# One more channel pair's convolution on TensorE in sequences 1, 3, 5 and 6 of an adaptive-norm, ternary-FFN and expert kernel

## The chip, the cores and the metric

The kernel runs on one core of a Trainium2 chip. The metric is the device time in microseconds (us) of one execution. Before the change three runs took 376.02, 379.48 and 379.63 us (median 379.48). Engines are named PE (TensorE), DVE (VectorE), ACT (ScalarE), POOL (GpSimd) and SP (SyncE, used here for loads).

## The reference

Two layers run over x of 8 sequences x 256 tokens x 256 features. Only the first layer's feed-forward part is touched by the change:

```python
def depthwise_conv1d(x_bcl, w, b):
    y = jax.lax.conv_general_dilated(x_bcl, w, window_strides=(1,), padding=[(1, 1)],
        dimension_numbers=('NCH', 'OIH', 'NCH'), feature_group_count=x_bcl.shape[1])
    return y + b[None, :, None]
# _L0_ffn_ref; bit_linear = int8-like tokens times ternary weights
h = bit_linear(x, w1)                      # 256 -> 1024 channels
h = depthwise_conv1d(h.transpose(0, 2, 1), conv_w, conv_b)   # 3 taps along the tokens
h = h.transpose(0, 2, 1)
h = jax.nn.silu(h)
return bit_linear(h, w2)                   # 1024 -> 256
# the layers
x = x + _L0_ffn_ref(_L0_cond_ref(x, itok_B_0_8, ...), ...)
x = x + _L1_ffn_ref(_L1_cond_ref(x, itok_B_0_6, ...), ...)   # 16 experts, 4 per token
```

`_L0_cond_ref` and `_L1_cond_ref` are adapters chosen per sequence (two small matmuls, a residual and a layer norm). `_L1_ffn_ref` routes every token to 4 of 16 experts.

## The kernel before

The first half of the span (to about 200 us) is a software pipeline over the 8 sequences. Each engine has its own list of stages, written out by hand in a loop over i, and executes them strictly in that order; a stage of sequence b is called with i minus a fixed number. Semaphores with counted values link the engines. The second half runs the experts over tiles of 128 tokens, which come back from memory where POOL's indirect DMAs put them (`send`, line 506). POOL can send a group of sequences only when the router has placed its tokens; the sequences are routed in groups (0 to 2, 3 to 4, 5 to 6, and 7).

Within a sequence the 1024 channels are handled as four pairs p of 2 x 128 channels, numbered m = 4 b + p. For each pair:

- PE `up_pair` (line 603) writes the pair into one of two PSUM tiles, `p_pair[m % 2]`;
- DVE `dequant_pair` (line 1136) multiplies it by the token scales into `gb[m % 2]`;
- for pairs 0, 1, 2 ACT `conv_centre` (line 875, two activations) writes bias and middle tap into `cb`, DVE `conv_sides` (lines 1147 and 1152, two operations each) adds the outer taps, and ACT `silu` (line 895, one activation of 512 columns) reads `cb`;
- for pair 3 (`PE_PAIRS`) PE `conv_pair` (line 614) multiplies `gb` by diagonal matrices, six fp32 matmuls into the same `p_pair` tile, and ACT `silu` (line 892, two activations) reads that tile with the bias. The next `up_pair` into this tile waits for this activation.

The other stages named below, with their lines: on PE `adapter0_quant` 582, `token_scales` 590, `hidden_by_token` 629, `adapter1_in` 655, `adapter0_hidden` 565, `adapter1_hidden` 663, `quant_by_channel` 636, `adapter1_out` 671 and 672, `adapter0_out` 573 and 574, `ffn_out` 643, `logits` 689, `places` 706 to 715; on ACT `adapter0_integers` 916 (writes qT), `token_scales` 856 (writes deq_bc), `adapter1_x` 856 (writes x1T), `hidden_round` 931 (writes zb), `scores` 965; on DVE `adapter1_stats` 1087 (reads what `adapter1_out` wrote, writes bn_c), `adapter0_stats` 1087 (bn_a), `hidden_scales` 1161, `hidden_residual` 1167, and `choose` 1202 to 1260, the routing of a whole group in one piece.

At the start POOL multiplies the identity by the convolution's weights to make the diagonal matrices (line 467), and later computes the layer norm's reciprocal roots (line 485), which DVE waits for.

Of the kernel before, what the change touches and what calls it, by code (L numbers as in the profile page):

```python
# [23 lines left out]
def build(nc, x, xT, id0, id1, l0_w1, l0_b1, l0_w2b2, l0_gamma, l0_beta, w1T, conv, w2T,  # L24
# [6 lines left out]
    NB, S, D = x.shape  # L31
# [8 lines left out]
    NP = FC // 2  # L40
# [6 lines left out]
    GT = max(TB * (hi - lo) for lo, hi in ROUTE)  # L47

    PE_PAIRS = (3,)  # L50
    RT = 8
    assert A1 == P and HI == P and TB == 2 and DK == 2 and ROUTE[-1][1] == NB

# [8 lines left out]
    with ExitStack() as ctx:  # L62
# [225 lines left out]
        def run(stage, b, *part):  # L288
            if 0 <= b < NB:
                stage(b, *part)  # L290
# [3 lines left out]
                if b == hi - 1:  # L294
                    stage(h, *part)

        def side_pairs(m):
            side = [p for p in range(NP) if p not in PE_PAIRS]
            return m // NP * len(side) + sum(p <= m % NP for p in side)

        def pe_pairs(m):
            return m + 1 - side_pairs(m)

        def tiles_of(h):
            return TB * ROUTE[h][0], TB * ROUTE[h][1]
# [131 lines left out]
        def _(pool):  # L437
# [25 lines left out]
            pool.wait_ge(s_conv_w, 16)  # L463
            for n, p in enumerate(PE_PAIRS):
                for c in range(2):
# [83 lines left out]
        def _(pe):  # L549
# [43 lines left out]
            def up_pair(b, p):  # L593
                m = NP * b + p
                if p == 0:
                    pe.wait_ge(s_tern, 1)
                    pe.wait_ge(s_qT, b + 1)
                if m >= 2:
                    pe.wait_ge(s_silu if (m - 2) % NP in PE_PAIRS else s_g, m - 1)
                for c in range(2):  # L600
                    ch = (2 * p + c) * P
                    for k in range(DK):
                        ins = pe.matmul(p_pair[m % 2][:, c * S:(c + 1) * S], ternary1[:, k, ch:ch + P],  # L603
                                        qT[b % 2][:, k, :], start=k == 0, stop=k == DK - 1)
                ins.then_inc(s_h, 1)

            def conv_pair(b, p):
                m = NP * b + p
                if b == 0:
                    pe.wait_ge(s_diag, len(PE_PAIRS) * 6)  # L610
                pe.wait_ge(s_g, m + 1)
                for c in range(2):
                    for k in range(3):
                        ins = pe.matmul(p_pair[m % 2][:, c * S:(c + 1) * S], diag[:, PE_PAIRS.index(p), c, k, :],  # L614
                                        gb[m % 2][:, c, k:k + S], start=k == 0, stop=k == 2)
                ins.then_inc(s_conv, 1)
# [118 lines left out]
            for i in range(3, NB + 4):  # L735
                run(adapter0_out, i - 1)
                run(ffn_out, i - 4, 0)
                run(quant_by_channel, i - 4, 1)
                run(conv_pair, i - 3, 3)
                if i - 6 < ROUTE[EARLY_GROUPS - 1][1]:  # L740
                    run_group(places, i - 6)
                run(normed_by_width, i - 5)
                run(ffn_out, i - 4, 1)
                run(up_pair, i - 2, 1)
                run(logits, i - 5)
                run(hidden_by_token, i - 3, 0)
                run(up_pair, i - 2, 2)
                run(adapter0_quant, i - 1)
                run(hidden_by_token, i - 3, 1)
                run(token_scales, i - 1)  # L750
                run(adapter1_in, i - 4)
                run(up_pair, i - 2, 3)
                run(adapter0_hidden, i)
                run(adapter1_hidden, i - 4)
                run(quant_by_channel, i - 3, 0)
                run(adapter1_out, i - 4)
                run(up_pair, i - 1, 0)
# [96 lines left out]
        def _(act):  # L854
# [10 lines left out]

            def conv_centre(b, p):
                m = NP * b + p
                act.wait_ge(s_g, m + 1)
                if b == 0:
                    act.wait_ge(s_conv_w, 16)  # L870
                if m >= 2:
                    act.wait_ge(s_silu, m - 1)
                for c in range(2):
                    ch = 2 * p + c
                    ins = act.activation(cb[m % 2][:, c, :], gb[m % 2][:, c, 1:S + 1], ACT.Identity,  # L875
                                         bias=convs[:, ch, 3:4], scale=convs[:, ch, 1:2])
                ins.then_inc(s_c0, 1)

            def silu(b, p):
                m = NP * b + p  # L880
                if p in PE_PAIRS:
                    act.wait_ge(s_conv, pe_pairs(m))
                else:
                    act.wait_ge(s_tap, side_pairs(m))
                if p == 0 and b >= 2:
                    act.wait_ge(s_sT, TB * (b - 1))
                if b == 1:
                    act.wait_ge(s_tern, 2)
                if p in PE_PAIRS:
                    for c in range(2):  # L890
                        ch = 2 * p + c
                        ins = act.activation(sbuf_s[b % 2][:, ch, :], p_pair[m % 2][:, c * S:(c + 1) * S], ACT.Silu,  # L892
                                             bias=convs[:, ch, 3:4])
                else:
                    ins = act.activation(sbuf_s[b % 2][:, 2 * p:2 * p + 2, :], cb[m % 2][:], ACT.Silu)  # L895
                ins.then_inc(s_silu, 1)
# [113 lines left out]
            for i in range(2, NB + 3):  # L1010
                run(conv_centre, i - 2, 2)
                run(adapter0_relu, i)
                run(hidden_integers, i - 3, 0)
                run(hidden_round, i - 3, 1)
                run(normed_rows, i - 5, 0)
                run(normed_rows, i - 5, 1)
                run(silu, i - 2, 1)
                if i == 2:
                    weight_integers(1, w2f, ternary2)
                run(hidden_integers, i - 3, 1)  # L1020
                run(silu, i - 2, 2)
                run(silu, i - 2, 3)
                run(normed_by_width, i - 4)
                run(conv_centre, i - 1, 0)
                run(adapter0_round, i)
                run(conv_centre, i - 1, 1)
                run(adapter0_integers, i)
                run_group(scores, i - 4)
                run(silu, i - 1, 0)
                run(token_scales, i)  # L1030
                run(adapter1_x, i - 3)
                run(hidden_round, i - 2, 0)
                run(adapter1_relu, i - 3)
# [25 lines left out]
        def _(dve):  # L1059
# [64 lines left out]
            def dequant_pair(b, p):  # L1124
                m = NP * b + p
# [2 lines left out]
                    dve.wait_ge(s_const, N_CONST)  # L1128
                if m % NP == 0:
                    dve.wait_ge(s_deq, b + 1)  # L1130
                if m >= 2 and (m - 2) % NP in PE_PAIRS:
                    dve.wait_ge(s_conv, pe_pairs(m - 2))
                elif m >= 2:
                    dve.wait_ge(s_c0, side_pairs(m - 2))
                    dve.wait_ge(s_tap, side_pairs(m - 2))
# [3 lines left out]

            def conv_sides(b, p):  # L1140
                m = NP * b + p
                dve.wait_ge(s_c0, side_pairs(m))
                dve.wait_ge(s_g, m + 1)
                marks = []
# [385 lines left out]
```

## Time and profile before

| | us |
|---|---|
| runs | 376.02, 379.48, 379.63 |
| profiled execution, device time | 376.68 |
| its span (first to last instruction) | 374.8 |
| PE busy | 315.4 (84%) |
| PE weight load (PEld) busy | 251.8 (67%) |
| DVE busy | 274.2 (73%) |
| ACT busy | 202.7 (54%) |
| POOL busy | 179.8 (48%) |
| mean granted TensorE clock, share of full | 0.935 |

The chain of work that ended last is by engine DVE 38%, PE 33%, issue 10%, POOL 8%, DMA 6%, ACT 2%. In the first half it runs almost wholly on DVE, in the second on PE.

How to read the rows further down: a row of the timeline gives start and length in us, engine, line, operation, output and inputs, how many instructions it merges, and in square brackets how long the engine had stood idle and what released it.
### The profile page before, as it was taken

To read this page: it belongs to the slowest core of one execution; us is meant where nothing else is said; L and a number is where in the kernel's file an instruction comes from. 1 tells how busy PE (TensorE), PEld (TensorE's weight loads), DVE (VectorE), ACT (ScalarE), POOL (GpSimd) and SP (SyncE) were. 2 spreads that over 40 slices of the span, in tenths; PEclk is the share of its full clock that TensorE was granted. 3 is DMA by queue.
4 is the path that set the end of the run, shared out by engine and by line. 5 is a ranking of instruction groups with operands and counts; after the bars stand their busy time and mean duration, and the time that the engine had idled before them with its cause. 6 is when DMAs were issued, how large, how long until landed. Compare 5 with 4: busy or idle time off the path is not lost.

```text
span 374.8 us, 7219 instructions
## 1 busy us (share of the span) xinstructions
PE 315.4 (84%) x1793; PEld 251.8 (67%) x1793; DVE 274.2 (73%) x913; ACT 202.7 (54%) x403; POOL 179.8 (48%) x223
## 2 busy tenths in 40 slices
PE   0851979999999767997596478999999999999995
PEld 0430658787979556886485356878888888888732
DVE  1377699999999999989965845783465556555695
ACT  1245787858787954899326337655544343434301
POOL 3420001131313014778477627777777777776630
PEclk9985799999999995998978969999999999999999
DMA  7723566545766302434172275797965554679697
GB/s 259 165 60 84 141 89 216 149 167 133 211 133 209 36 0 60 125 91 136 42 149 106 73 198 156 231 233 201 296 195 170 149 156 136 199 216 373 212 366 245
DMA packets 56119, 61.52 MB, mean 164 GB/s; under 512 B 10754, under 2 KB 51213, under 8 KB 56080
## 3 DMA queue, kind: packets, MB, share of 16 engines
q1 hardware_dynamic: 46400, 40.78, 41.2%
q0 software_dynamic: 6864, 16.86, 12.6%
q10 hardware_dynamic: 2816, 3.42, 2.7%
q8 instruction: 16, 0.26, 0.3%
q14 instruction: 23, 0.19, 0.2%
HBM read 39.85 MB, written 23.15 MB: 168 GB/s over the span
## 4 chain that ended last, share of the span: by engine, by line
DVE 38%; PE 33%; issue 10%; POOL 8%; DMA 6%; ACT 2%; SPq 2%; DVEq 0%; POOLq 0%; ACTq 0%
PE p_tok L778 13%; PE p_tok L800 6%; DVE cb L1147 5%; DVE q L1161 5%; POOL done L539 5%; DVE gb L1136 4%; DVE cb L1152 4%; PE p_pair L769 3%; DMA rows<-done 2%; DVE ya L1099 2%; POOL sent L506 2%; DVE ya L1095 2%; DMA w2b<-in_l_w2b 2%; DVE bn_a L1087 2%; DVE q L1121 1%
## 5 line engine op out<-in xcount | busy, mean ns | idle before, releaser
L778 PE MATMUL p_tok<-gate_up,x1T 128*128 x316 | 82.6, 384 | 0.0
L506 POOL DMA_INDIRECT sent<-rows,dest x64 | 64.1, 1002 | 27.8 <-issue 18.0
L1369 DVE SCALAR_TENSOR_TENSOR ya<-zk,act,p_tok 128x128 f32<-128x128 f32 x79 | 27.4, 347 | 50.6 <-ACT zk L977 50.1
L778 PEld LDWEIGHTS p_tok<-gate_up,x1T 128*128 128x128 f32 x316 | 54.7, 193 | 4.9 <-issue 0.6
L800 PE MATMUL p_tok<-down,za 128*128 x158 | 48.0, 387 | 0.1
L856 ACT ACTIVATE x1T<-p_pair 128x256 f32<-128x256 f32 x79 | 30.2, 382 | 32.7 <-PE p_pair L769 32.6
L977 ACT ACTIVATE zk<-p_tok 128x128 f32<-128x128 f32 x79 | 21.9, 278 | 35.8 <-PE p_tok L778 35.8
L539 POOL DMA_INDIRECT done<-zb,home x31 | 31.1, 1004 | 10.9 <-issue 4.6
L769 PE MATMUL p_pair<-ident,act 128*128 128x128 f32 x158 | 30.9, 279 | 5.5 <-DMA act<-sent 5.5
L769 PEld LDWEIGHTS p_pair<-ident,act 128*128 128x128 f32 x158 | 22.4, 145 | 13.4 <-issue 5.8
L875 ACT ACTIVATE cb<-gb,convs 128x256 f32<-128x256 f32 x48 | 26.1, 593 | 5.2 <-DVE gb L1136 4.9
L800 PEld LDWEIGHTS p_tok<-down,za 128*128 128x128 f32 x158 | 23.8, 191 | 6.6 <-issue 0.7
L485 POOL TENSOR_SCALAR rstd_c<-mv_c 128x2 f32<-128x2 f32 x8 | 2.6, 322 | 50.9 <-DVE mv_c L1090 50.9
L485 POOL TENSOR_SCALAR rstd_a<-mv_a 128x2 f32<-128x2 f32 x8 | 2.6, 330 | 48.6 <-DVE mv_a L1090 48.6
L1136 DVE TENSOR_TENSOR gb<-p_pair,deq_bc 128x512 f32<-128x512 f32 x32 | 21.7, 678 | 5.6 <-PE p_pair L603 5.6
L1147 DVE SCALAR_TENSOR_TENSOR cb<-gb,convs,cb 128x256 f32<-128x256 f32 x48 | 23.1, 521 | 0.0
L603 PE MATMUL p_pair<-qT,ternary 128*128 128x256 bf16 x128 | 21.8, 303 | 1.0 <-ACT act L892 0.9
L1152 DVE SCALAR_TENSOR_TENSOR cb<-gb,convs,cb 128x256 f32<-128x256 f32 x48 | 22.4, 506 | 0.0
L614 PE MATMUL p_pair<-gb,diag 128*128 128x256 f32 x96 | 22.1, 379 | 0.0
L494 POOL TENSOR_TENSOR x1b<-xs,bup 128x256 f32<-128x256 f32 x16 | 12.7, 817 | 18.7 <-DVE xs L1167 18.5
L895 ACT ACTIVATE act<-cb 128x512 f32<-128x512 f32 x24 | 15.0, 626 | 10.5 <-DVE cb L1152 10.3
L1161 DVE TENSOR_REDUCE q<-p_tok 128x1 f32<-128x1024 f32 x16 | 19.4, 1212 | 1.6 <-PE p_tok L629 1.6
(244 smaller groups left out, 734.4 us busy)
## 6 DMA issues: line engine op xcount, KB each, us to landing
act<-sent SPq DMA_DIRECT2D x79, 129.0 KB, 2.3
gate_up<-in_gate_upT SPq DMA_DIRECT2D x4, 1024.0 KB, 7.7
rows<-done SPq DMA_DIRECT2D x8, 512.0 KB, 7.5
sent<-pad SPq DMA_DIRECT2D x17, 129.0 KB
ga<-in_l_gamma SPq DMA_DIRECT2D x16, 128.0 KB, 4.1
be<-in_l_beta SPq DMA_DIRECT2D x16, 128.0 KB, 5.4
down<-in_downT SPq DMA_DIRECT2D x4, 512.0 KB, 8.7
xTb<-in_xT SPq DMA_DIRECT2D x7, 256.0 KB, 3.1
```

What stands on the lines that cost most here:

```text
L506: pool.indirect_dma_start(out=sent[:, :], in_=rows[:, t % RT, c, :], in_offset=None, out_offset=bass.IndirectOffsetOnAxis(ap=dest[:, t, c: ...
L539: pool.indirect_dma_start(out=done[:, :], in_=yr[n % YR], in_offset=None, out_offset=bass.IndirectOffsetOnAxis(ap=home[:, n % YR:n % YR + ...
L769: ins = pe.transpose(p_pair[n % 2][:, k * P:(k + 1) * P], xr[n % XR][:, k * P:(k + 1) * P], ident[:])
L778: ins = pe.matmul(p_tok[:, n % 2 * 512:n % 2 * 512 + 2 * HI], xTe[n % 2][:, k, :], gate_up[:, bass.ds(e, 1), k, :], start=k == 0, stop=k = ...
L800: pe.matmul(y_place(n), hTe[n % 2], down[:, bass.ds(e, 1), :], start=True, stop=True).then_inc(e_y, 1)
L856: return act.activation(o, i_, ACT.Copy)
L875: ins = act.activation(cb[m % 2][:, c, :], gb[m % 2][:, c, 1:S + 1], ACT.Identity, bias=convs[:, ch, 3:4], scale=convs[:, ch, 1:2])
L1136: dve.tensor_tensor(gb[m % 2][:, :, 1:S + 1], p_pair[m % 2][:, :].rearrange("p (c t) -> p c t", c=2), deq_bc[b % 2][:].rearrange("p (a t) ...
L1147: marks.append(mark(dve.scalar_tensor_tensor(cb[m % 2][:, c, :], gb[m % 2][:, c, 0:S], convs[:, ch, 0:1], cb[m % 2][:, c, :], ALU.mult, AL ...
L1152: ins = dve.scalar_tensor_tensor(cb[m % 2][:, c, :], gb[m % 2][:, c, 2:S + 2], convs[:, ch, 2:3], cb[m % 2][:, c, :], ALU.mult, ALU.add)
L1161: link(dve.tensor_reduce(q[:, 0, :], p_tok[:, j * F:(j + 1) * F], AX_X, ALU.max, apply_absolute_value=True))
L1369: dve.scalar_tensor_tensor(he[n % 2], sg[n % 2], xr[n % XR][:, D + 1:D + 2], p_tok[:, n % 2 * 512 + HI:n % 2 * 512 + 2 * HI], ALU.mult, AL ...
```

## The change

For (b, 1) with b in 1, 3, 5, 6 the convolution leaves ACT (`conv_centre`) and DVE (`conv_sides`) and becomes a `conv_pair` on PE, in the loop step of `up_pair(b, 2)`, right behind it. ACT's `silu(b, 1)` for these reads PSUM with two activations instead of one from `cb`, and is called a loop step earlier, behind `token_scales(b + 1)`. The helpers that count semaphore values (`side_pairs`, `pe_pairs`) go by the new set. The diagonal matrices are made for two pairs, so POOL issues 12 multiplications at the start instead of 6.

```diff
-    PE_PAIRS = (3,)
+    PE_PAIRS = (1, 3)
+    PE_CONV = {(b, 3) for b in range(NB)} | {(b, 1) for b in (1, 3, 5, 6)}
...
+        def on_pe(m):
+            return (m // NP, m % NP) in PE_CONV
...
                 if m >= 2:
-                    pe.wait_ge(s_silu if (m - 2) % NP in PE_PAIRS else s_g, m - 1)
+                    pe.wait_ge(s_silu if on_pe(m - 2) else s_g, m - 1)
...
             def conv_pair(b, p):
                 m = NP * b + p
+                if not on_pe(m):
+                    return
...
                 run(up_pair, i - 2, 2)
+                run(conv_pair, i - 2, 1)
                 run(adapter0_quant, i - 1)
...
             def conv_centre(b, p):
                 m = NP * b + p
+                if on_pe(m):
+                    return
...
-                run(silu, i - 2, 1)
+                if (i - 2, 1) not in PE_CONV:
+                    run(silu, i - 2, 1)
...
                 run(silu, i - 1, 0)
                 run(token_scales, i)
+                if (i - 1, 1) in PE_CONV:
+                    silu(i - 1, 1)
                 run(adapter1_x, i - 3)
...
             def conv_sides(b, p):
                 m = NP * b + p
+                if on_pe(m):
+                    return
```

On PE, in the step that holds `up_pair(3, 2)`, this stands before (the two L603 rows are `up_pair` of pairs 2 and 3; lines of the old kernel):

```order
L629 MATMUL p_tok<-ident,act 128x128 x8
L603 MATMUL p_pair<-qT,ternary 128x256 x4
L582 MATMUL p_a<-ident,za 128x128 x4
L629 MATMUL p_tok<-ident,act 128x128 x8
L590 MATMUL p_a<-ident,q 128x128 x2
L655 MATMUL p_c<-ident,xs 128x128 x4
L603 MATMUL p_pair<-qT,ternary 128x256 x4
L565 MATMUL p_a<-xTb,w1b 64x256 x2
```

And after the change, at the same place (lines are those of the new kernel, 3 to 5 higher: L606 is `up_pair`, L619 `conv_pair`, L585 `adapter0_quant`):

```order
L634 MATMUL p_tok<-ident,act 128x128 x8
L606 MATMUL p_pair<-qT,ternary 128x256 x4
L619 MATMUL p_pair<-gb,diag 128x256 x6
L585 MATMUL p_a<-ident,za 128x128 x4
L634 MATMUL p_tok<-ident,act 128x128 x8
L593 MATMUL p_a<-ident,q 128x128 x2
L660 MATMUL p_c<-ident,xs 128x128 x4
L606 MATMUL p_pair<-qT,ternary 128x256 x4
L568 MATMUL p_a<-xTb,w1b 64x256 x2
```

Six fp32 matmuls stand ahead of `adapter0_quant` and all that follows it. The second `up_pair` row (pair 3) now waits for `silu` of pair 1.

On ACT, in the step in which the first group's `scores` is computed (sequence 5's pair 0 is activated here), this stands before (L875 is `conv_centre(5, 1)`, L916 `adapter0_integers`, L895 `silu(5, 0)`, the L856 rows are `token_scales` and `adapter1_x`):

```order
L875 ACTIVATE cb<-gb,convs 128x256 x2
L916 ACTIVATE qT<-p_a 128x512
L965 ACT_TABLE_LOAD
L965 ACTIVATE score<-lg 128x96
L895 ACT_TABLE_LOAD
L895 ACTIVATE act<-cb 128x512
L856 ACTIVATE deq_bc<-p_a 128x256
L856 ACTIVATE x1T<-p_c 128x512
```

And after, in the same step (L924 is `adapter0_integers`, L900 `silu(5, 1)`):

```order
L924 ACTIVATE qT<-p_a 128x512
L973 ACT_TABLE_LOAD
L973 ACTIVATE score<-lg 128x96
L903 ACT_TABLE_LOAD
L903 ACTIVATE act<-cb 128x512
L862 ACTIVATE deq_bc<-p_a 128x256
L900 ACTIVATE act<-p_pair,convs 128x256 x2
L862 ACTIVATE x1T<-p_c 128x512
```

`conv_centre(5, 1)` is gone, and `silu(5, 1)` stands behind both table loads, between `token_scales` and `adapter1_x`.

## Rows read from the trace of the kernel before

**Rows 1.** Window table: PE, PEld, DVE, ACT, POOL busy, then clock, DMA share, GB/s

```profile
98.37:116.72 18.35, 17.92 (x124) 15.18 (x122) 17.97 (x49) 15.04 (x25) 3.68 (x6) 1.00 0.67 186
116.72:145.44 28.72, 20.91 (x141) 17.20 (x140) 27.58 (x98) 19.64 (x33) 3.68 (x6) 0.93 0.16 30
```

**Rows 2.** The page's costliest groups: busy us, mean ns, idle before

```profile
L1147 DVE SCALAR_TENSOR_TENSOR cb<-gb,convs,cb 128x256 f32<-128x256 f32 x48 | 23.1, 521 | 0.0
...
L1152 DVE SCALAR_TENSOR_TENSOR cb<-gb,convs,cb 128x256 f32<-128x256 f32 x48 | 22.4, 506 | 0.0
L614 PE MATMUL p_pair<-gb,diag 128*128 128x256 f32 x96 | 22.1, 379 | 0.0
```

**Rows 3.** Timeline, DVE, end of a steady step, sequence 4 (start, us)

```profile
106.70 0.87 DVE L1147 SCALAR_TENSOR_TENSOR cb<-gb,convs,cb 128x256 f32<-128x256 f32 x2
...
108.28 1.22 DVE L1161 TENSOR_REDUCE q<-p_tok 128x1 f32<-128x1024 f32 x1
...
109.92 0.67 DVE L1136 TENSOR_TENSOR gb<-p_pair,deq_bc 128x512 f32<-128x512 f32 x1
...
110.51 0.75 DVE L1087 BATCH_NORM_STATS2 bn_c<-p_c 128x6 f32<-128x256 f32 x2
```

**Rows 4.** Timeline, PE, the same step

```profile
101.90 0.60 PE L603 MATMUL p_pair<-qT,ternary 128*128 128x256 bf16 x4
...
102.34 0.64 PE L582 MATMUL p_a<-ident,za 128*128 128x128 f32 x4
...
109.85 0.59 PE L672 MATMUL p_c<-wup,zk 128*128 128x256 f32 x2
```

**Rows 5.** Timeline, ACT, the same step

```profile
98.64 0.84 ACT L892 ACTIVATE act<-p_pair,convs 128x256 f32<-128x256 f32 x2 [1.05 <-PE p_pair L614]
...
103.34 0.57 ACT L916 ACTIVATE qT<-p_a 128x512 bf16<-128x512 f32 x1
...
104.49 0.63 ACT L895 ACTIVATE act<-cb 128x512 f32<-128x512 f32 x1 [0.58 <-DVE cb L1152]
...
105.03 0.37 ACT L856 ACTIVATE deq_bc<-p_a 128x256 f32<-128x256 f32 x1
```

**Rows 6.** Timeline, PE and DVE, around sequence 1

```profile
50.80 0.66 PE L582 MATMUL p_a<-ident,za 128*128 128x128 f32 x4 [0.80 <-ACT za L909]
...
59.74 2.76 PE L614 MATMUL p_pair<-gb,diag 128*128 128x256 f32 x12
...
63.43 0.61 PE L603 MATMUL p_pair<-qT,ternary 128*128 128x256 bf16 x4
...
65.01 0.68 DVE L1136 TENSOR_TENSOR gb<-p_pair,deq_bc 128x512 f32<-128x512 f32 x1
```

**Rows 7.** Timeline, PE, ACT and DVE, around sequence 5

```profile
120.70 0.64 PE L582 MATMUL p_a<-ident,za 128*128 128x128 f32 x4
...
122.29 1.28 ACT L965 ACT_TABLE_LOAD   x1
...
128.28 0.67 DVE L1136 TENSOR_TENSOR gb<-p_pair,deq_bc 128x512 f32<-128x512 f32 x1
```

**Rows 8.** Timeline, PE and DVE, around sequence 6

```profile
141.57 0.24 PE L706 MATMUL p_tok<-mask_b,before 128*128 128x96 bf16 x1 [4.12 <-DVE xs L1167]
...
150.81 1.06 PE L582 MATMUL p_a<-ident,za 128*128 128x128 f32 x4
...
158.12 0.75 DVE L1087 BATCH_NORM_STATS2 bn_c<-p_c 128x6 f32<-128x256 f32 x2
```

**Rows 9.** Window table again, two stretches before and after the clock rises

```profile
148.00:150.00 2.00, 2.00 (x11) 1.94 (x12) 1.96 (x7) 1.34 (x3) 1.39 (x3) 0.50 0.74 141
...
151.00:152.00 1.00, 1.00 (x8) 1.00 (x7) 1.00 (x3) 0.10 (x1) 1.00 (x2) 0.62 0.49 66
```

**Rows 10.** Timeline, POOL, at the start

```profile
8.72 3.52 POOL L467 TENSOR_SCALAR diag<-ident,convs 128x128 f32<-128x128 f32 x6 [4.72 <-DMA convs<-in_conv]
...
18.11 1.10 POOL L485 TENSOR_SCALAR rstd_a<-mv_a 128x2 f32<-128x2 f32 x1 [4.93 <-DVE mv_a L1090]
```

More of the change, by code:

```diff
@@ L295, in run_group, with pe_pairs @@
                     stage(h, *part)
+        def on_pe(m):
+            return (m // NP, m % NP) in PE_CONV
+        def pe_pairs(m):
+            return sum(on_pe(n) for n in range(m + 1))
         def side_pairs(m):
[L298 to L302, printed above, removed]
+            return m + 1 - pe_pairs(m)
         def tiles_of(h):
@@ L880, in silu @@
                 m = NP * b + p
-                if p in PE_PAIRS:
+                if on_pe(m):
                     act.wait_ge(s_conv, pe_pairs(m))
@@ L888, in silu @@
                     act.wait_ge(s_tern, 2)
-                if p in PE_PAIRS:
+                if on_pe(m):
                     for c in range(2):
@@ L1130, in dequant_pair @@
                     dve.wait_ge(s_deq, b + 1)
-                if m >= 2 and (m - 2) % NP in PE_PAIRS:
+                if m >= 2 and on_pe(m - 2):
                     dve.wait_ge(s_conv, pe_pairs(m - 2))
@@ L1141, in conv_sides @@
                 m = NP * b + p
+                if on_pe(m):
+                    return
                 dve.wait_ge(s_c0, side_pairs(m))
```

## The prediction

> **What bounds the kernel now.** I read first where the chain of work that ended last runs: DVE in the first half, PE in the second. The change touches the first half only, so next come the window tables of its steps. In a steady step, where all stages of four sequences are under way, the period is 18.35 us, DVE is busy for 17.97 and PE for 17.92 [rows 1]. Both are full. A busy share of PE is modelled, so I then read the starts of its rows in the timeline: a group of four fp32 transposes starts 0.44 us after the `up_pair` ahead of it [rows 4], with no idle time between, and the step has only small waits of this kind (18.35 - 17.92 = 0.43 us by the window). The third view is who waits for whom at the end of the step: `adapter1_out` ends at 109.85 + 0.59 = 110.44, and DVE, with no idle time, starts reading its result at 110.51 [rows 3, 4]. PE's slack to DVE there is 0.07 us. The two engines are critical together, and a move of work from the one to the other pays only where the receiver has a hole.
>
> **What is removed.** `conv_sides` are four DVE operations of 521 and 506 ns [rows 2], 2.05 us by their lengths. They overlap: the pair starts at 106.70 and the next operation at 108.28 [rows 3]. So DVE gets 1.58 us back per sequence, 6.3 us in all. ACT loses two activations of `conv_centre`, and its `silu` becomes two of together 0.84 us in place of one of 0.63 [rows 5]. ACT is the third engine, and its busy time (15.04 of 18.35 [rows 1]) hides this; what counts on ACT is the order.
>
> **What is added on PE.** One `conv_pair` is 12 instructions. The group of line 614 takes 2.76 us in the timeline including its tail [rows 6], and I take 2.6 for the time until the next group can start. All of it lies ahead of `adapter0_quant`, and behind that in the same list are `token_scales`, `adapter1_in`, `up_pair(b, 3)`, `adapter1_hidden`, `adapter1_out`. Besides, `up_pair(b, 3)` now waits for `silu(b, 1)`, which on ACT stands behind `adapter0_integers`, `silu(b, 0)` and `token_scales`.
>
> **Sequence 3 (steady step), worked on the times of the like step of sequence 4.** `conv_pair` starts at 102.35 when `gb` is ready, and ends at 104.95; `adapter0_quant` starts then instead of at 102.34. ACT's qT moves from 103.34 to 105.6, `silu(b, 0)` to 106.1, deq_bc to 106.8 [rows 5], `silu(b, 1)` runs from 107.05 to 107.9. PE waits for it 0.9 us; in exchange the small waits of PE for ACT behind the old `adapter0_quant` fall away, so I keep 2.5 to 2.6 as the net delay. `up_pair(b, 3)` ends at 108.55, DVE is ready for it at 109.92 - 1.58 = 108.3. Until here DVE has gained 1.4 us. But `adapter1_out` ends at about 113.0 in place of 110.44, and DVE reads it at once: 110.51 becomes 113.05. DVE stands idle 3.9 us, and the step is **2.5 us longer**. Nothing gives it back in the next step, since DVE has no hole and PE reached it with 0.07 us to spare.
>
> **Sequence 1.** The pipeline is not yet full, and PE waits 0.80 us for za at this place [rows 6]. I follow the list as above: `conv_pair(1, 1)` runs from 50.4 to 53.0, the waits take up a little, and `conv_pair(1, 3)` starts 2.5 us late, at 62.2. Then `silu(1, 3)` and `up_pair(2, 1)` are 2.5 late (63.43 becomes 65.95 [rows 6]), and that ends at 66.55 where DVE wanted it at 65.01: **1.6 us longer**. DVE's gain is inside this difference.
>
> **Sequence 5.** Its step holds the first `scores`, with two table loads of 1.28 us around it on ACT [rows 7]. Before, qT was done ahead of them, and PE found `up_pair(5, 3)` free to run. Now `adapter0_quant` starts at 123.3 instead of 120.70, qT at 123.95, the table loads and the scores take until 127.4, `silu(5, 0)`, deq_bc and `silu(5, 1)` until 129.0. `up_pair(5, 3)` ends at 129.65, and DVE's `dequant_pair(5, 3)`, before at 128.28 [rows 7], starts at 129.7: **1.4 us longer** instead of 1.6 shorter. What PE is late beyond this (about 3 us) is hidden: behind `dequant_pair(5, 3)` DVE routes a whole group, and the step is 28.72 us with PE busy for 20.91 [rows 1].
>
> **Sequence 6.** Its `conv_pair` follows that hole. PE idled 4.12 us ahead of `places` [rows 8], and then the granted clock is 0.50 (1.2 GHz) until it rises between 151 and 152 [rows 9]. `adapter0_quant` stands at 150.81 [rows 8], so the first 0.8 us of `conv_pair` would be at the low clock and it ends at 153.8, 3.0 us later. Along the same path as for sequence 3 `adapter1_out` ends at 161.2, and DVE's read moves from 158.12 [rows 8] to 161.25: **3.1 us longer**. Two bounds, since the trace of before cannot show the clock of the new schedule: at full clock from the start `conv_pair` waits only for `gb` and the step is 1.3 longer; at the low clock throughout it takes 5.2, and the step is 5.3 longer.
>
> **At the start** POOL makes 12 diagonal products instead of 6. Six took 3.52 us, and POOL then stood idle 4.93 before DVE's first statistics [rows 10]; six more fit into that idle time with 1.4 us left. Cost 0; if DVE's statistics came earlier by more than that, each microsecond would count.
>
> **The sum** is 1.6 + 2.5 + 1.4 + 3.1 = 8.6 us. The expert half starts when POOL has sent its rows, and POOL waits for the last statistics of the pipeline, so the whole of it goes on to the end. Against the profiled execution (376.68 us, span 374.8) it gives 385.3. The three runs lie at two levels, 376.0 and 379.5; the profile belongs to the lower. On the median it would be 388.1. I take the middle, 386.7 us.
>
> **A rule weighed.** The Trainium skill ("Perfetto Trace Analysis", Identifying the Most-Contended Engine) says to improve the engine most in contention, and that for TensorE the weight loads' busy share tells more than the matmuls'. By that rule DVE is the engine to relieve, and PEld is at 15.18 of 18.35 us [rows 1], so 2.5 more would fit. The sum by it is the relief alone, 370.4 us. The starts in [rows 4] speak against it: they follow each other without gaps.
>
> **The rivals.**
> - *DVE's relief is the whole story (faster).* PE catches up inside each step, and 6.3 us come back: 370.4 us. For it: DVE is on the chain nearly everywhere, PEld is not full. Against it: the 0.07 us between `adapter1_out` and its reader. It decides if PE could run `conv_pair` in less than 1.6 us of net delay. 0.1.
> - *The lateness is absorbed (no change).* Sequence 1 and 5 gain up to 1.6 each because ACT comes in time (no wait of `up_pair(b, 3)`), sequences 3 and 6 lose 2.5 and 1.3 to 3.1: between +0.6 and +2.4, 377.3 to 379.1 us. For it: PE's holes are just there. Against it: the table loads, and line 603 waiting for line 892. 0.15.
> - *Slower as summed.* 0.75. Within it the clock decides: PE's idle time ahead of `places` shrinks from 4.1 to about 2.7 us, since PE is 3 late there and DVE 1.4. If the clock then stays up, sequence 6 costs 1.3, and the total is 6.8 (383.5 us); if the low stretch is longer, 10.8 (387.5).
>
> The Trainium skill ("TensorE: Matmul & The Clock Gate", HAM oscillation) says that long gaps of PE lead back to the low clock; the trace agrees with 0.50 behind the gap of 4.12 us.
>
> **Range and chances.** Slower by more than 1% (3.8 us, about what a measurement of this kernel tells from no change) is 0.75, within 1% 0.15, faster 0.1. The range goes up to 387.5 plus the 2.8 us between profile and median, 390.3, and a little for contention that I did not price: 391. Downwards it takes in 383.5 and the upper part of the second rival, to 378.
>
> **What the new profile would show.** In the step of sequence 3: period of about 20.9 us, PE without gaps, DVE idle about 4 us ahead of line 1087 (bn_c), released by PE. In sequence 1: DVE idle ahead of `dequant_pair(2, 1)`. In sequence 5: DVE idle ahead of `dequant_pair(5, 3)`, with ACT's two table loads ahead of `silu(5, 1)`. In sequence 6: the clock at the new line 619. POOL's first root still waits for DVE. I would be wrong if `conv_pair` took clearly less than 2.6 us of PE, if DVE showed no idle time ahead of bn_c, or if PE's starts in the steady step had room that the merged rows hide.

## The result and the profile after

The changed kernel takes 386.32 us (median of 4 runs, 385.82 to 387.3) against 378.34 us for the kernel before (median of 4, 376.02 to 379.63). The ratio is 1.0217, with a 95% interval of [1.0186, 1.0248]: slower by about 8 us. The forecast was 386.7 us. The head of the page after (busy us, share of the span, instructions) and its chain of work by engine:

```profile
span 384.9 us, 7293 instructions
...
PE 326.1 (85%) x1841; PEld 260.1 (68%) x1841; DVE 269.3 (70%) x897; ACT 199.0 (52%) x399; POOL 183.1 (48%) x229
...
PE 44%; DVE 19%; issue 10%; POOL 9%; DMA 8%; SPq 5%; ACT 5%; DVEq 0%; POOLq 0%; ACTq 0%
```

DVE's busy time fell from 274.2 to 269.3 us, PE's rose from 315.4 to 326.1, and the last chain moved from DVE (38%, now 19%) to PE (33%, now 44%). The window table after, in stretches from one bn_c to the next (columns as in [rows 1]): the step of sequence 3, the unchanged step behind it, the step of sequence 5 with the routing, the step of sequence 6.

```profile
76.93:98.07 21.14, 20.37 (x135) 17.31 (x133) 16.58 (x45) 12.57 (x23) 3.68 (x6) 1.00 0.51 154
98.07:116.45 18.38, 17.95 (x125) 15.20 (x124) 18.00 (x47) 14.56 (x26) 3.69 (x6) 1.00 0.52 158
116.45:145.07 28.62, 24.95 (x166) 21.48 (x164) 24.48 (x88) 21.07 (x33) 3.67 (x6) 1.00 0.30 86
145.07:167.11 22.04, 17.05 (x107) 13.92 (x106) 18.61 (x50) 10.62 (x21) 11.88 (x14) 0.92 0.23 78
```

The step of sequence 3 takes 21.14 us where a full step took 18.35 [rows 1], and the step behind it 18.38: the loss is neither repeated nor given back. In it PE is busy for 20.37 us, DVE for 16.58. Whom DVE waited for between 46 and 200 us of the kernel after (us in total, times, longest):

```profile
DVE bn_c L1098 <- PE p_c L677: 6.9, 2, 4.0
DVE gb L1147 <- PE p_pair L606: 3.8, 4, 3.1
DVE bn_a L1098 <- PE p_a L577: 2.1, 2, 1.2
```

None of these three waits stood in the same list of the kernel before, where DVE waited for PE only 4.5 us in all. Two of them the prediction placed: `adapter1_out` ahead of bn_c (3.98 us in the step of sequence 3, 2.94 in that of sequence 6), and `up_pair` ahead of `dequant_pair` (3.10 of the 3.8 us in the step of sequence 5). The third, `adapter0_out` ahead of bn_a (`adapter0_stats`), it did not name. Of its 2.1 us 1.22 lie in the step of sequence 1; the other 0.87 lie at 45.95 us, ahead of any moved pair.

The step of sequence 3 in the timeline after, PE, then ACT, then DVE (the counterpart of [rows 3] to [rows 5]):

```profile
86.58 0.60 PE L606 MATMUL p_pair<-qT,ternary 128*128 128x256 bf16 x4
87.13 2.86 PE L619 MATMUL p_pair<-gb,diag 128*128 128x256 f32 x12
89.83 0.60 PE L585 MATMUL p_a<-ident,za 128*128 128x128 f32 x4
...
92.75 0.61 PE L606 MATMUL p_pair<-qT,ternary 128*128 128x256 bf16 x4 [0.77 <-ACT act L900]
...
97.44 0.59 PE L677 MATMUL p_c<-wup,zk 128*128 128x256 f32 x2
```

```profile
90.46 0.60 ACT L924 ACTIVATE qT<-p_a 128x512 bf16<-128x512 f32 x1 [3.42 <-PE p_a L585]
...
91.86 0.83 ACT L900 ACTIVATE act<-p_pair,convs 128x256 f32<-128x256 f32 x2
```

```profile
93.40 0.69 DVE L1147 TENSOR_TENSOR gb<-p_pair,deq_bc 128x512 f32<-128x512 f32 x1 [0.20 <-PE p_pair L606]
98.07 0.76 DVE L1098 BATCH_NORM_STATS2 bn_c<-p_c 128x6 f32<-128x256 f32 x2 [3.98 <-PE p_c L677]
```

`conv_pair` takes PE from 87.13 to 89.83, 2.70 us start to start, `up_pair(3, 3)` waits 0.77 for ACT, and DVE stands idle 3.98 us ahead of bn_c. The wait of 0.77 us costs little on balance. From the start of `adapter0_quant` to that of `up_pair(b, 3)` PE takes 2.92 us here (89.83 to 92.75), and before it took 2.83 in the like step (102.34 [rows 4] to 105.17), with small waits in other places:

```profile
105.17 0.60 PE L603 MATMUL p_pair<-qT,ternary 128*128 128x256 bf16 x4
```

The 2.70 us of `conv_pair` and these 0.09 are together the 2.78 us by which the step is longer, to 0.01.

DVE's list runs almost without gaps through the first half, so the price of each moved pair can be read from DVE's own rows, as the distance between two fixed rows of its list, here for the two kernels (us; starts in brackets):

| | from, to | before | after | difference | forecast |
|---|---|---|---|---|---|
| sequence 1 | bn_a of 2, bn_c of 1 | 29.21 (44.59, 73.80) | 30.98 (45.95, 76.93) | +1.77 | +1.6 |
| sequence 3 | bn_c, next bn_c | 18.36 (73.80, 92.16) | 21.14 (76.93, 98.07) | +2.78 | +2.5 |
| sequence 5 | bn_c, start of the routing | 18.36 (110.51, 128.87) | 19.99 (116.45, 136.44) | +1.63 | +1.4 |
| sequence 6 | bn_c, next bn_c | 20.61 (137.51, 158.12) | 22.04 (145.07, 167.11) | +1.43 | +3.1 |

Together 7.61 us. The spans differ by 10.1. Of the rest 1.36 us lie ahead of 46 us, before any moved pair, and 1.1 behind the bn_c at 199.23 before and 208.22 after (to the end 175.6 and 176.7 us).

There is one profile of each kernel, so it matters how well a distance repeats. Where the pair of a step is not moved, the distance of sequence 1 is 29.22 or 29.23 us in six other kernels of the experiments, that of sequence 6 is 20.59 to 20.62 in five, and that of sequence 5 is 18.35 or 18.36 in four but 18.66 in two. The stretch from that bn_c to the end is 175.2 to 177.4 us over all the kernels below, so 1.1 us there is within its scatter.

In the step of sequence 1 the wait lies elsewhere than forecast. The first row is of the kernel before, the other two of the changed kernel:

```profile
59.51 0.75 DVE L1087 BATCH_NORM_STATS2 bn_a<-p_a 128x6 f32<-128x256 f32 x2
```

```profile
62.29 0.76 DVE L1098 BATCH_NORM_STATS2 bn_a<-p_a 128x6 f32<-128x256 f32 x2 [1.22 <-PE p_a L577]
...
68.17 0.69 DVE L1147 TENSOR_TENSOR gb<-p_pair,deq_bc 128x512 f32<-128x512 f32 x1 [0.18 <-PE p_pair L606]
```

Counted from bn_a of sequence 2 (44.59 and 45.95), the next bn_a comes at 14.92 us before and at 16.34 after: 1.42 of the 1.77 us are lost by then. `dequant_pair(2, 1)`, at 65.01 before [rows 6], is the row at 68.17, and DVE waits only 0.18 us there.

### The profile page after: what moved, and what is told of

Read it like the earlier page. It is cut to its first block, busy times and chain, and to the rows that moved or that the text cites. A ratio compares the mean times of both kernels' runs of the same rounds, so it can differ in the third digit from the quotient of the medians.

```text
span 384.9 us, 7293 instructions
## 1 busy us (share of the span) xinstructions
PE 326.1 (85%) x1841; PEld 260.1 (68%) x1841; DVE 269.3 (70%) x897; ACT 199.0 (52%) x399; POOL 183.1 (48%) x229
## 4 chain that ended last, share of the span: by engine, by line
PE 44%; DVE 19%; issue 10%; POOL 9%; DMA 8%; SPq 5%; ACT 5%; DVEq 0%; POOLq 0%; ACTq 0%
PE p_tok L784 8%; PE p_pair L619 6%; POOL done L542 6%; PE p_tok L806 4%; PE p_pair L606 3%; DMA act<-sent 3%; DMA rows<-done 3%; PE p_pair L775 2%; PE p_tok L641 2%; PE p_a L568 2%; PE p_tok L648 2%; SPq L317 2%; POOL sent L509 2%; PE p_a L576 2%; DMA w2b<-in_l_w2b 2%
## 5 line engine op out<-in xcount | busy, mean ns | idle before, releaser
L619 PE MATMUL p_pair<-gb,diag 128*128 128x256 f32 x144 | 33.5, 381 | 1.2 <-DVE gb L1147 1.2
L619 PEld LDWEIGHTS p_pair<-gb,diag 128*128 128x128 f32 x144 | 26.4, 189 | 5.5 <-DVE gb L1147 2.0
L606 PE MATMUL p_pair<-qT,ternary 128*128 128x256 bf16 x128 | 21.3, 298 | 7.4 <-ACT act L900 7.3
L883 ACT ACTIVATE cb<-gb,convs 128x256 f32<-128x256 f32 x40 | 21.8, 595 | 4.6 <-DVE gb L1147 4.6
L606 PEld LDWEIGHTS p_pair<-qT,ternary 128*128 128x128 bf16 x128 | 13.1, 108 | 12.5 <-ACT act L900 9.0
L946 ACT ACTIVATE q2T<-p_tok 128x1024 bf16<-128x1024 f32 x16 | 16.3, 1017 | 7.5 <-PE p_tok L641 7.5
```

## The experiments

The kernels of each group of experiments ran on one chip and share the runs of the kernel before. S1, S3, S5 and S6 are the four distances of the table above; a price or a gain is the difference to the kernel before.

**Each pair alone.** Four kernels, each the changed kernel with one of the four pairs moved:

```diff
-    PE_CONV = {(b, 3) for b in range(NB)} | {(b, 1) for b in (1, 3, 5, 6)}
+    PE_CONV = {(b, 3) for b in range(NB)} | {(b, 1) for b in (1,)}
```

The other three have (3,), (5,) and (6,) in place of (1,).

Sequence 1 alone, expected:

> The changed kernel with only (1, 1) on PE; (3, 1), (5, 1) and (6, 1) are back on ACT and DVE. Theory A (each sequence has its own price, set by where PE's list stands to DVE's; in the changed kernel the first statistics of adapter 1 moved from 73.80 to 76.93 us of which 1.36 came ahead of any moved work): DVE idle ahead of dequant_pair(2, 1), price 1.6 to 1.8 us, so about 1.7 us over the kernel before. Theory B (the loss comes from something common to the program, such as the start or the expert half, and not from the moved pairs): the whole 8 us here too.

Sequence 3 alone, expected:

> Only (3, 1) on PE, the full-pipeline step. Theory A: DVE waits about 4 us ahead of bn_c in that step, price 2.5 to 2.8 us, all of it kept to the end; the other steps as before. Theory B (PE's lateness is made up in the following steps when they carry no moved pair): a price of 2.7 at bn_c that shrinks in the next two steps, under 1 us at the end.

Sequence 5 alone, expected:

> Only (5, 1) on PE, the step with the first scores on ACT. Theory A (silu(5, 1) behind the table loads holds up_pair(5, 3)): DVE waits 3 us ahead of dequant_pair(5, 3), price 1.4 to 1.7 us, fixed by the time the routing begins and not by PE's later lateness. Theory B (the step has a hole, so the pair is cheap there): a gain of 1 to 1.6 us.

Sequence 6 alone, expected:

> Only (6, 1) on PE, the step behind the first routing. Theory A: bn_c moves 1.3 us if PE runs at its full clock when conv_pair starts, 3.1 if the low stretch ends as in the kernel before, DVE waiting 2 to 4 us for PE. Here PE's idle time ahead of places is the full 4.1 us as in the kernel before, so I expect the low clock to come and the price to be nearer to 3.1; in the changed kernel it was 1.4. Theory B: the clock does not matter, 1.4 here too.

| moved | median us | before us | ratio, 95% interval | price in its own step, us |
|---|---|---|---|---|
| (1, 1) | 380.96 | 378.0 | 1.0083 [1.0060, 1.0107] | S1 +1.76 (45.94 to 76.91) |
| (3, 1) | 381.49 | 378.0 | 1.0102 [1.0070, 1.0134] | S3 +2.78 (74.67 to 95.81) |
| (5, 1) | 380.05 | 378.0 | 1.0070 [1.0031, 1.0109] | S5 +2.05 (110.70 to 131.11) |
| (6, 1) | 380.49 | 378.0 | 1.0083 [1.0047, 1.0119] | S6 +3.08 (138.29 to 161.98) |

Each is slower on its own. The prices of sequences 1 and 3 are the same alone and together, to 0.01 us; with (3, 1) alone the next two steps take 18.38 and 18.66 (to the routing), so theory B of that run, a loss that is made up, is out. With (1, 1) alone the wait expected ahead of `dequant_pair(2, 1)` is again not the main one: DVE waits 1.23 us ahead of bn_a, as in the changed kernel.

The whole times are less clear than the steps. By the ratios the four kernels are 3.1, 3.9, 2.6 and 3.1 us slower, where the steps give 1.76, 2.78, 2.05 and 3.08. For (1, 1) the price of the step lies outside the interval (2.3 to 4.0 us), so about 1 us of its loss stays unexplained. In its profile 0.30 us more lie in the step that leads to the routing and 1.2 us behind the bn_c at 202.78.

Two prices differ from those in the changed kernel, and in both PE's clock differs. With (6, 1) alone PE comes to `conv_pair` on the low clock:

```profile
142.35 0.21 PE L711 MATMUL p_tok<-mask_b,before 128*128 128x96 bf16 x1 [4.11 <-DVE xs L1180]
...
150.74 1.06 PE L606 MATMUL p_pair<-qT,ternary 128*128 128x256 bf16 x4
151.59 3.29 PE L619 MATMUL p_pair<-gb,diag 128*128 128x256 f32 x12
```

In the changed kernel it idles half as long ahead of `places`, is back at the full clock before `conv_pair`, and then waits for DVE:

```profile
149.14 0.20 PE L711 MATMUL p_tok<-mask_b,before 128*128 128x96 bf16 x1 [2.16 <-DVE xs L1180]
...
155.77 0.60 PE L606 MATMUL p_pair<-qT,ternary 128*128 128x256 bf16 x4
157.15 2.86 PE L619 MATMUL p_pair<-gb,diag 128*128 128x256 f32 x12 [0.78 <-DVE gb L1147]
```

The window table gives the clock of both (first (6, 1) alone, then the changed kernel; the third figure from the end is the clock, 0.50 is 1.2 GHz):

```profile
150.00:152.00 2.00, 2.00 (x10) 1.68 (x9) 2.00 (x5) 0.26 (x1) 1.67 (x3) 0.50 0.28 72
152.00:154.00 2.00, 2.00 (x9) 1.73 (x8) 2.00 (x3) 0.00 (x0) 1.84 (x3) 0.84 0.52 163
```

```profile
151.00:153.00 2.00, 2.00 (x11) 1.56 (x11) 1.90 (x7) 1.10 (x3) 0.00 (x0) 0.50 0.00 0
153.00:155.00 2.00, 2.00 (x16) 1.74 (x15) 1.93 (x6) 0.47 (x1) 1.38 (x2) 0.79 0.47 135
```

The low stretch comes in both. Relative to the bn_c ahead of it (138.29 and 145.07), the clock rises between 13.7 and 15.7 us in the one and between 7.9 and 9.9 us in the other. It is tempting to put this down to the shorter gap, 2.16 us in place of 4.11. The kernel with `scores` early (below) speaks against that: its gap is 2.15 us, yet the clock rises only between 12.9 and 14.9 us behind its bn_c (143.06), and `conv_pair` starts at the low clock.

```profile
147.12 0.20 PE L711 MATMUL p_tok<-mask_b,before 128*128 128x96 bf16 x1 [2.15 <-DVE xs L1180]
...
155.34 3.42 PE L619 MATMUL p_pair<-gb,diag 128*128 128x256 f32 x12
```

```profile
154.00:156.00 2.00, 2.00 (x10) 1.66 (x9) 2.00 (x7) 0.91 (x2) 1.60 (x2) 0.50 0.45 53
156.00:158.00 2.00, 2.00 (x9) 1.66 (x9) 2.00 (x4) 0.00 (x0) 1.98 (x3) 0.83 0.51 152
```

What the price follows is when PE gets through `conv_pair`. Counted from bn_c, `adapter0_quant` starts at 13.30 us in the kernel before [rows 8], at 14.77 in the changed one, at 15.54 with `scores` early and at 16.42 with (6, 1) alone; that is 1.47, 2.24 and 3.12 us later, and the prices are 1.43, 2.21 and 3.08. Why the low stretch ends where it does stays open.

With (5, 1) alone PE idles 3.67 us for `silu(5, 1)`, and the rows behind that wait are nearly twice as long as in the changed kernel (L606 1.04 and L568 1.97 us in place of 0.61 and 1.08).

```profile
129.43 1.04 PE L606 MATMUL p_pair<-qT,ternary 128*128 128x256 bf16 x4 [3.67 <-ACT act L900]
130.40 1.97 PE L568 MATMUL p_a<-xTb,w1b 128*64 128x256 f32 x4
```

That accounts for S5 of 2.05 instead of 1.63: the 0.43 us of line 606 lie on the way to `dequant_pair(5, 3)`. The changed kernel has the same wait of 3.67 us and keeps its clock. Why the one keeps it and the other not was not tried.

**No pair moved.**

```diff
-    PE_CONV = {(b, 3) for b in range(NB)} | {(b, 1) for b in (1, 3, 5, 6)}
+    PE_CONV = {(b, 3) for b in range(NB)} | set()
```

> The changed kernel with no pair moved: only the six more diagonal products of POOL at the start are left. In the profiles of the changed kernel and of the four single moves the second statistics (bn_a of sequence 2) stood at 44.75 to 45.95 us against 44.59 in the one profile of the kernel before. Theory A (POOL is idle there, cost 0; the spread is the first transfers and the clock): same time within 0.3%, POOL idle about 3 us ahead of its first root. Theory B (POOL and DVE or the transfers get in each other's way): 0.5 to 1.3 us slower.

Measured: 377.1 us (12 runs) against 377.84 (22 runs), ratio 0.9986 [0.9964, 1.0008], no change. Its bn_a of sequence 2 stands at 44.73, close to that before the change (44.59), and S1 is 29.23. So the 1.36 us ahead of the first moved pair in the profile of the changed kernel are no effect of the six more products; there PE's first matmul came 0.42 us later, with its transfer, and the rows at 20 and at 43 us ran at half speed where the kernel before had just come back to full (line 576 in 1.06 us at 43.42, line 573 in 0.60 at 42.66). The relief run below has the start of the kernel before, unchanged, and there bn_a stands at 45.75 with the same slow rows (line 573 in 1.06 us at 43.23): this stretch varies by over 1 us without any change. POOL in the changed kernel:

```profile
7.78 6.99 POOL L470 TENSOR_SCALAR diag<-ident,convs 128x128 f32<-128x128 f32 x12 [3.78 <-DMA convs<-in_conv]
...
18.54 1.10 POOL L488 TENSOR_SCALAR rstd_a<-mv_a 128x2 f32<-128x2 f32 x1 [2.82 <-DVE mv_a L1101]
```

It still waits 2.82 us for DVE, against 4.93 in [rows 10].

**A third of the matmuls.** The four moved convolutions issue only their middle tap on PE, 2 matmuls instead of 6.

```diff
-                    for k in range(3):
+                    taps = (1,) if p == 1 else range(3)
+                    for k in taps:
...
-                                        gb[m % 2][:, c, k:k + S], start=k == 0, stop=k == 2)
+                                        gb[m % 2][:, c, k:k + S], start=k == taps[0], stop=k == taps[-1])
```

> The changed kernel in which the four moved convolutions issue only their middle tap on PE: 2 matmuls instead of 6, so 1.73 us less of PE each (4 x 0.433); the outer taps of these pairs are left out of the result. Everything else, the waits and ACT's order too, stays. Theory A (PE's own time is the price in the steps of sequences 1, 3 and 6): the step of sequence 3 costs 2.78 - 1.73 = 1.05 us instead of 2.78, sequence 1 about 0.3 to 0.8, sequence 6 about 0.4; in the step of sequence 5 the table loads stay behind a later qT, which comes 1.7 earlier, so it costs 0 in place of 1.6. In all about 6 us under the changed kernel. Theory B (the wait of up_pair(b, 3) for silu(b, 1) is the price, not the matmuls): under 2 us less.

Measured: 379.6 us, ratio 1.0056 [1.0034, 1.0077]; the changed kernel has 1.0217, so 1.6% or 6.1 us are gone, as theory A says. S1 costs 0.02 us (expected 0.3 to 0.8), S3 1.06 (expected 1.05), S5 0.31 (0), S6 0.46 (0.4). The wait of `up_pair(b, 3)` for `silu(b, 1)` is still there, 0.77 us in the steps of sequences 3 and 6 as in the changed kernel, so it is not the price in these steps; PE's time is. In the step of sequence 3 the two matmuls take 0.97 us from start to start (84.95 to 85.92), and the price is 1.06. In the step of sequence 5 the wait of 3.67 us is there too, and behind it line 606 runs at the low clock (1.03 us at 129.55), which is more than the 0.31.

```profile
94.17 0.76 DVE L1099 BATCH_NORM_STATS2 bn_c<-p_c 128x6 f32<-128x256 f32 x2 [2.56 <-PE p_c L678]
```

Even with a third of the matmuls DVE still waits 2.56 us for PE in the step of sequence 3.

**DVE's relief alone.** The kernel before without `conv_sides` of the four pairs, with one operation of one column to signal; the outer taps of these pairs are left out of the result.

```diff
                 marks = []
+                if p == 1 and b in (1, 3, 5, 6):
+                    dve.tensor_scalar(cb[m % 2][:, 1, 0:1], cb[m % 2][:, 1, 0:1], 1.0, None, ALU.mult).then_inc(s_tap, 1)
+                    return
                 for c in range(2):
```

> The kernel before with DVE relieved of conv_sides(b, 1) for b in 1, 3, 5, 6 and nothing put on PE: one operation of one column is left to signal, the outer taps of these pairs are left out of the result. It measures what DVE's relief alone is worth. Theory A (PE and DVE are critical together in the full steps): sequence 3 gives 0.1 to 0.4 us only and so does 6, since adapter1_out then keeps DVE waiting; sequence 5 gives about 1.4, since the routing follows; sequence 1 about 1.4; in all 3 to 3.5 us, about 375. Theory B (DVE alone bounds the first half): 4 x 1.4 = 5.6 us.

Measured: 374.21 us, ratio 0.9901 [0.9867, 0.9934], 3.7 us faster. S1 gives 0.98 us (expected 1.4), S3 0.02 (0.1 to 0.4), S5 1.53 (1.4), S6 0.28, in all 2.8 (3 to 3.5). This is the plainest evidence that PE has no slack in a full step: DVE can be relieved of about 1.5 us of work for nothing, and the step stays at 18.34 us. DVE then waits for PE:

```profile
92.32 0.76 DVE L1087 BATCH_NORM_STATS2 bn_c<-p_c 128x6 f32<-128x256 f32 x2 [1.41 <-PE p_c L672]
```

So even a convolution that cost PE nothing would have brought 1% here, and 1.53 of the 2.8 us in the one step that leads to the routing.

**Scores earlier on ACT.** The changed kernel with `scores` one place further up, where ACT waits for PE's transposes.

```diff
+                run_group(scores, i - 4)
                 run(adapter0_integers, i)
-                run_group(scores, i - 4)
```

> The changed kernel with ACT's scores one place earlier, ahead of adapter0_integers, so that the first table load and the activation fall into the time in which ACT waits for PE's transposes. Theory A (the table loads between qT and silu(5, 1) are what holds the step of sequence 5): dequant_pair(5, 3) comes 1.3 to 1.6 us earlier, and the total is about 1.5 us less. Theory B (PE's lateness alone holds it): no change.

Measured: 385.22 us, ratio 1.0179 [1.0138, 1.0220]. S5 is 18.38 us, 1.61 less than in the changed kernel and the same as in the kernel before (18.36). The first table load now lies in ACT's idle time:

```profile
126.18 1.28 ACT L973 ACT_TABLE_LOAD   x1
128.48 0.28 ACT L973 ACTIVATE score<-lg 128x96 f32<-128x96 f32 x1 [1.02 <-DVE lg L1198]
129.59 0.60 ACT L924 ACTIVATE qT<-p_a 128x512 bf16<-128x512 f32 x1 [0.83 <-PE p_a L585]
130.20 1.28 ACT L903 ACT_TABLE_LOAD   x1
```

So the first table load and the scores behind it were the price of sequence 5; the second load still stands between qT and `silu(5, 1)`. The step is back at its old length and not shorter: DVE waits for PE as long as it was relieved.

```profile
133.83 0.69 DVE L1147 TENSOR_TENSOR gb<-p_pair,deq_bc 128x512 f32<-128x512 f32 x1 [1.52 <-PE p_pair L606]
```

Half of the gain was lost in the next step, where S6 costs 2.21 instead of 1.43, since the low clock lasted into `conv_pair(6, 1)` (rows above). The total moved by 0.4%, with overlapping intervals, so the whole-kernel gain is not settled, while that of the step is.

**Two places with a hole.** First pair (7, 1), whose step has no adapter 0 work on PE, with `scores` early:

```diff
-    PE_CONV = {(b, 3) for b in range(NB)} | {(b, 1) for b in (1, 3, 5, 6)}
+    PE_CONV = {(b, 3) for b in range(NB)} | {(7, 1)}
...
+                run_group(scores, i - 4)
                 run(adapter0_integers, i)
-                run_group(scores, i - 4)
```

> Only (7, 1) on PE, with scores ahead of adapter0_integers. In that step PE has no adapter 0 work left and idled 2.0 us. Theory A: up_pair(7, 3) waits for ACT's table loads and silu(7, 1) until about where DVE arrives 1.6 us earlier than before; the second routing begins 0.5 to 1.6 us earlier. Theory B (the step costs as that of sequence 5): 1.4 us later.

From the bn_c at 158.82 the second routing starts at 173.43, 14.61 us instead of 15.54 (158.12 to 173.66): 0.93 us earlier, as theory A says. The early `scores` alone do not do this: in the run of the section above, where (7, 1) is not moved, the same distance is 15.56. No gain shows at the end: 377.15 us, ratio 1.0002 [0.9977, 1.0027], whose lower end is 0.9 us. The next distance (180.57 to 199.09 us is 18.52, before 18.42) gives back only 0.1 of it, so a gain of this size is at the edge of what these runs can tell.

Then pair 2 of sequences 5 and 7, whose `conv_sides` run on DVE behind the routing, while PE has little to do ahead of `adapter0_hidden` and then idles ahead of `places`:

```diff
-    PE_PAIRS = (1, 3)
-    PE_CONV = {(b, 3) for b in range(NB)} | {(b, 1) for b in (1, 3, 5, 6)}
+    PE_PAIRS = (2, 3)
+    PE_CONV = {(b, 3) for b in range(NB)} | {(5, 2), (7, 2)}
...
                 run(up_pair, i - 2, 3)
+                run(conv_pair, i - 2, 2)
...
-                if (i - 2, 1) not in PE_CONV:
+                if not {(i - 2, 1), (i - 2, 2)} & PE_CONV:
                     run(silu, i - 2, 1)
...
-                run(silu, i - 2, 2)
+                if (i - 2, 2) not in PE_CONV:
+                    run(silu, i - 2, 2)
...
                 run(adapter1_relu, i - 3)
+                if (i - 1, 2) in PE_CONV:
+                    if (i - 1, 1) not in PE_CONV:
+                        silu(i - 1, 1)
+                    silu(i - 1, 2)
```

> The same idea put where PE has a hole: the kernel before with pair 2 of sequences 5 and 7 on PE (diagonals for pairs 2 and 3), none of pair 1. conv_pair(5, 2) stands behind up_pair(5, 3), where PE idled 2.1 us ahead of adapter0_hidden; conv_sides(5, 2), which DVE ran behind the routing (138.46 us in the kernel before), is gone, and PE's lateness of 0.5 to 1 us lies ahead of a stretch in which PE idles 4.1 us. Sequence 7 the same way ahead of the second routing. ACT's silu of pairs 1 and 2 of these two sequences moves to the end of the step. Theory A (a moved pair pays where the receiver has a hole and the next reader of its list is late anyway): 1.5 us less per sequence, about 3 us in all, 0.8% under the kernel before; bn_c to bn_c over the first routing 19.0 instead of 20.6. Theory B (any further fp32 convolution on PE costs at least what DVE saves): 0 to 2 us slower.

Measured: 375.63 us (10 runs) against 377.69 (21 runs), ratio 0.9945 [0.9922, 0.9968]: faster than the kernel before by 2.1 us, and the fastest complete kernel of this study. Behind the first routing bn_c to bn_c is 19.01 us (138.43 to 157.44), 1.60 less than before and as expected. Behind the second, 180.14 to 197.86, it is 17.72 against 18.42, 0.70 less instead of 1.5: there the next bound comes up at once, POOL's root, for which DVE waits 0.78 us. The first row below is `conv_pair(5, 2)` on PE, the second this wait.

```profile
126.12 2.86 PE L619 MATMUL p_pair<-gb,diag 128*128 128x256 f32 x12 [1.07 <-DVE gb L1153]
```

```profile
182.32 0.87 DVE L1112 SCALAR_TENSOR_TENSOR yk<-p_c,mv_c,ga 128x256 f32<-128x256 f32 x2 [0.78 <-POOL rstd_c L489]
```

## Why the prediction held, and where its terms were off

- *PE and DVE are critical together.* PE's part is shown: the relief of DVE alone leaves the full step at 18.34 us, and one `conv_pair` more makes it 21.14. That DVE would hold the step if PE were relieved is read from its rows (busy 17.97 of 18.35 us [rows 1]); no run took work from PE.
- *1.58 us of DVE per pair.* Borne out where DVE is the only bound: 1.53 us in S5 of the relief run, 1.60 behind the first routing in the last kernel.
- *Sequence 3, 2.5 us.* It is 2.78. The mechanism is the one described, to the row (DVE idle 3.98 where 3.9 was said). Two terms were a little too small: `conv_pair` takes 2.70 us from start to start, not 2.6, and from the end of `up_pair(3, 3)` to the end of `adapter1_out` it is 4.67 us (93.36 to 98.03), where the forecast went from 108.55 to 113.0, 4.45. The trace of before has 4.67 us there as well (105.77 to 110.44), so this was a slip in the working.
- *Sequence 1, 1.6 us: the number was near, the wait was another.* It is 1.77. The forecast had DVE idle ahead of `dequant_pair(2, 1)`, by way of `silu(1, 3)` and `up_pair(2, 1)`. DVE waited 0.18 us there; by then 1.42 us had been lost ahead of bn_a, where it waited 1.22 us for `adapter0_out` (line 577), a stage that the working of this step left out. In the kernel before `adapter0_out` ended at 58.15 us, 1.36 ahead of bn_a; counted from bn_a of sequence 2 it ends 2.74 us later in the changed kernel (62.25), which leaves the 1.4 us. Both stand behind the same `conv_pair(1, 1)` in PE's list, and that the two ways come out close to each other is luck.
- *Sequence 5, 1.4 us.* 1.63. DVE waits 3.10 us for `up_pair(5, 3)` behind the two table loads, and the run that moves the first load and the scores ahead of qT takes 1.61 us, this price, away. That PE's further lateness is hidden by the routing also held: from the start of the routing to bn_c it is 8.63 us (136.44 to 145.07), before 8.64.
- *Sequence 6, 3.1 us: the step that missed.* It said that the clock would rise at the same place as in the kernel before, with the first 0.8 us of `conv_pair` at the low clock. In the changed kernel the low stretch came and was over before `conv_pair` began, and the price was 1.43, next to the bound of 1.3 that was given for the full clock. The run with (6, 1) alone, where PE's idle time and clock are as in the kernel before, gave 3.08, so the 3.1 was the price of the move by itself. The sum carried the clock of the old schedule over to the new one. That the lateness of sequence 5 shortens the gap ahead of `places` stood under the rivals and did not enter it; whether the shorter gap is what ended the low stretch earlier is not shown, since a gap of 2.15 us with `scores` early went with a price of 2.21.
- *POOL at the start, 0.* Held (0.9986 [0.9964, 1.0008]); POOL has 2.82 us left rather than 1.4: it started 0.94 us earlier (7.78, before 8.72 [rows 10]) and DVE's statistics came 0.43 later.
- *The sum.* 7.6 us by the steps instead of 8.6; the ratio says 8.2 (0.0217 x 378.34). That the forecast of 386.7 us lies so close to the median is in part luck: it was put halfway between two levels of the kernel before, and the 1.67 us too many for sequence 6 were set against 0.68 too few in the other three. The two levels were no more than three draws: 22 later runs of the kernel before lie spread from 375.96 to 379.31 us.
- *The rule weighed.* By the weight loads' busy share PE had 3 us of room in a full step (15.18 of 18.35 us), and by the prediction's reckoning the relief of DVE should have paid 6.3 us. Relieving DVE alone paid 0.02 us in a full step (S3) and 1.53 in the step that DVE alone bounds (S5). The Trainium skill ("Perfetto Trace Analysis", Identifying the Most-Contended Engine) says to optimize the engine with the highest occupancy first, and to judge TensorE's room by the weight loads' busy share. The runs agree with that in the step of sequence 5 and disagree in a full step, where the measurement decides.

## What to carry to other kernels

Where two engines are both full in a pipeline step, and each reads what the other has just written, a move of work from one to the other can cost its whole length, whatever the sender saves (here 2.78 us for 2.70 us of matmuls in a full step); look at the last wait of the step, not at the busy shares. The move pays where the receiver idles and the sender is alone on the path: two pairs moved to the places around the routing gave -0.5%, where four in other places had given +2.2%. When a step is made to wait for another engine's list, count what stands ahead in that list (here two table loads of 1.28 us), and see what of it can go first.

## What was not expected of the hardware

The price of one and the same insertion on PE went with the clock that it met: 3.08 us behind a gap of 4.11 us, 1.43 behind one of 2.16, but 2.21 behind one of 2.15, as the low clock ended 6 us sooner, relative to the bn_c ahead, in the second than in the first and 5 us sooner than in the third. The length of the gap alone did not tell where the low stretch would end. The same holds for the gap that the change itself made in the step of sequence 5: behind 3.67 us of idle time line 606 took 1.04 us with (5, 1) alone and 1.03 with a third of the matmuls, but 0.61 in the changed kernel. And at that place a gap of 2.10 us, which the kernel before has too without a fall of the clock (line 565 in 1.05 us at 126.23), was followed by the low clock in the relief run:

```profile
126.40 1.94 PE L565 MATMUL p_a<-xTb,w1b 128*64 128x256 f32 x4 [2.10 <-ACT deq_bc L856]
```

So a forecast of a step of this kernel behind such a gap (2.10 to 4.11 us here) should carry both clocks as bounds.
